# Source and target terms as columns of the value projection, and waits for constants on the next instruction

### What is the reference?

```python
# layer 0: attention by dot products, 4 heads of 64
agg = segment_sum(alpha[:, :, None] * v[src], dst)
out = (agg + x @ Wskip + bskip).reshape(N, 256) @ Wout + bout
x = _layernorm(x + layernorm(out + x) * ln_g + ln_b)

# layer 1: graph attention, 4 heads of 64
h = (x @ W).reshape(N, H, HD)
al_src = jnp.einsum('nhd,hd->nh', h, a_src)
al_dst = jnp.einsum('nhd,hd->nh', h, a_dst)
e = leaky_relu(al_src[src] + al_dst[dst], 0.2)
alpha = segment_softmax(e, dst)
out = segment_sum(alpha[:, :, None] * h[src], dst)
...
```

### What does the change do?

The two sets of small products are gone. `w1` has eight columns more, to which GpSimd copies `wa` at the start, and one product of 264 columns gives values, source terms and target terms. The source terms thus come out with the nodes on the partitions; they are kept as eight numbers a node and stored with the axes turned, four bytes at a time. `wait_alone` adds its increment only where the value is not a Python integer.

```diff
 def wait_alone(eng, sem, value):
     eng.wait_ge(sem, value)
-    eng.sem_inc(SHARED["waits_passed"], 1)
+    if not isinstance(value, int):
+        eng.sem_inc(SHARED["waits_passed"], 1)
...
-        w1 = sb("w1", [P, 2, D])
+        w1 = sb("w1", [P, 2, D + 2 * H0])
...
-        as_ = [sb(f"as{i}", [H0, 2, P]) for i in range(2)]
+        as_ = [sb(f"as{i}", [P, 2 * H0]) for i in range(2)]
...
             def pool_init(pool):
                 pool.memset(half_pow[:, :], -0.5).then_inc(s_init, 1)
-                pool.wait_ge(s_init, 1)
+                pool.tensor_copy(w1[:, :, D:D + 2 * H0], wa[:, :, :]).then_inc(s_init, 1)
+                pool.wait_ge(s_init, 2)
                 pool.wait_ge(s_w, 96)
...
             def pe_init(pe):
                 pe.wait_ge(s_w, 96)
+                pe.wait_ge(s_init, 2)
...
-                sp.dma_start(w["as1"][:, :, bass.ds(jj * P, P)], as_[tp][:, :, :]).then_inc(s_out[tp], 16)
+                sp.dma_start(w["as1"][:, :, bass.ds(jj * P, P)].rearrange("h k p -> p (h k)"), as_[tp][:, :], allow_slow_non_contiguous=True).then_inc(s_out[tp], 16)
...
                     for c in range(2):
-                        nc.tensor.matmul(pp[:, D:2 * D], x1T[:, c, :], w1[:, c, :], start=c == 0, stop=c == 1)
-                    for c in range(2):
-                        nc.tensor.matmul(pp[:, 0:H0], x1T[:, c, :], wa[:, c, H0:2 * H0], start=c == 0, stop=c == 1)
-                    for c in range(2):
-                        m = nc.tensor.matmul(pp[0:H0, P:2 * P], wa[:, c, 0:H0], x1T[:, c, :], start=c == 0, stop=c == 1)
+                        m = nc.tensor.matmul(pp[:, 0:D + 2 * H0], x1T[:, c, :], w1[:, c, :], start=c == 0, stop=c == 1)
                     m.then_inc(PE_.sem, 1)
...
-                    nc.scalar.activation(v1[tp][:, :], pp[:, D:2 * D], ACT.Copy)
-                    nc.scalar.activation(ad[tp][:, :], pp[:, 0:H0], ACT.Copy, scale=0.8)
-                    nc.scalar.activation(as_[tp][:, 0, :], pp[0:H0, P:2 * P], ACT.Copy)
-                    nc.scalar.activation(as_[tp][:, 1, :], pp[0:H0, P:2 * P], ACT.Copy, scale=0.2).then_inc(AC.sem, 1)
+                    nc.scalar.activation(v1[tp][:, :], pp[:, 0:D], ACT.Copy)
+                    nc.scalar.activation(ad[tp][:, :], pp[:, D + H0:D + 2 * H0], ACT.Copy, scale=0.8)
+                    nc.scalar.activation(as_[tp][:, 0::2], pp[:, D:D + H0], ACT.Copy)
+                    nc.scalar.activation(as_[tp][:, 1::2], pp[:, D:D + H0], ACT.Copy, scale=0.2).then_inc(AC.sem, 1)
```

More of the change, by code:

```diff
@@ L1521, in load @@
             def load(sp):
-                for a, d in ((wout, w["wout"]), (w1, w["w1"])):
+                for a, d in ((wout, w["wout"]), (w1[:, :, 0:D], w["w1"])):
                     sp.dma_start(a[:, :, :], d.rearrange("(c p) n -> p c n", p=P)).then_inc(s_w, 16)
```

### What did one profiled run look like?

How to read it: one execution, slowest core, us unless ns; L and a number is a source line. 1 busy time by engine, 2 the same in 40 slices (tenths; PEclk the granted TensorE clock), 3 DMA queues, 4 the chain that set the end, 5 groups by cost and what they waited for, 6 DMA issues and landing times. The chain is left out here.

```text
span 4209.2 us, 75724 instructions
## 1 busy us (share of the span) xinstructions
PE 3842.8 (91%) x27713; PEld 2926.6 (70%) x27714; DVE 2343.3 (56%) x4742; ACT 2062.7 (49%) x3697; POOL 589.5 (14%) x595
## 2 busy tenths in 40 slices
PE   4999969999999999599998888889979998996999
PEld 2555536666666666377777776678868887885888
DVE  7999835555555555399998898600002220002665
ACT  1555536666666666388887788500000010002554
POOL 0000001111111111100005566400000000000222
PEclk9999979999999999799999999999989998997999
DMA  2555562222222322433242332165644435554342
GB/s 66 213 228 220 212 205 96 103 84 106 103 84 96 108 88 71 167 111 107 98 169 89 102 104 88 62 182 145 146 146 150 147 128 179 145 145 152 141 145 99
DMA packets 185141, 550.29 MB, mean 131 GB/s; under 512 B 44903, under 2 KB 148529, under 8 KB 151217
## 3 DMA queue, kind: packets, MB, share of 16 engines
q1 hardware_dynamic: 184096, 540.23, 37.5%
q10 hardware_dynamic: 784, 6.55, 0.5%
HBM read 374.52 MB, written 172.19 MB: 130 GB/s over the span
## 5 line engine op out<-in xcount | busy, mean ns | idle before, releaser
L2005 PE MATMUL g_acc<-g_r,g_ct 128*128 128x256 f32 (+1 forms) x3750 | 862.9, 383 | 61.3 <-DMA g_r<-d_r 19.9
L931 ACT ACTIVATE a_sm<-a_p_t 128x1024 f32<-128x1024 f32 (+1 forms) x800 | 668.5, 836 | 370.6 <-PE a_p_t L874 370.4
L888 PE MATMUL a_p_o<-a_sm,a_v 128*64 128x128 f32 x10000 | 749.1, 281 | 85.6 <-ACT a_sumT L938 85.6
L888 PEld LDWEIGHTS a_p_o<-a_sm,a_v 128*64 128x64 f32 x10000 | 555.5, 137 | 377.1 <-issue 212.7
L2005 PEld LDWEIGHTS g_acc<-g_r,g_ct 128*128 128x128 f32 x3750 | 704.5, 192 | 161.2 <-issue 68.8
L874 PE MATMUL a_p_t<-ident,a_sm 128*128 128x128 f32 x5000 | 715.5, 281 | 41.3 <-ACT a_sm L925 26.1
L925 ACT ACTIVATE a_sm<-a_sm,a_negm 128x1024 f32<-128x1024 f32 (+1 forms) x600 | 706.8, 1178 | 85.0 <-DVE a_negm L991 84.6
L1011 DVE CUSTOM_DVE_ANT_0 a_sm<-a_p_s,a_full 128x400 f32<-128x400 f32 x800 | 429.3, 572 | 485.9 <-PE a_p_s L860 481.6
L874 PEld LDWEIGHTS a_p_t<-ident,a_sm 128*128 128x128 f32 x5000 | 559.1, 142 | 151.1 <-issue 128.0
L860 PE MATMUL a_p_s<-a_kt,a_q 64*128 64x400 f32 x1600 | 401.5, 560 | 34.2 <-DMA a_full<-d_logs 21.9
L1027 DVE SCALAR_TENSOR_TENSOR a_sm<-a_a_bc,a_al 128x3200 f32<-128x3200 f32 x100 | 355.1, 3551 | 34.0 <-DMA a_a_bc<-d_as 15.8
(11 more groups left out here) (244 smaller groups left out, 3926.7 us busy)
## 6 DMA issues: line engine op xcount, KB each, us to landing
a_mask<-d_full SPq DMA_DIRECT2D x75, 1600.0 KB, 6.8
g_ct<-d_ct SPq DMA_DIRECT2D x75, 1600.0 KB, 8.2
d_logs<-logs SPq DMA_DIRECT2D x25, 1664.0 KB, 6.9
a_full<-d_logs SPq DMA_DIRECT2D x25, 1664.0 KB, 7.5
d_ct<-ct SPq DMA_DIRECT2D x25, 1600.0 KB, 5.3
d_full<-a_full SPq DMA_DIRECT2D x25, 1600.0 KB, 5.4
a_a_bc<-d_as SPq DMA_DIRECT2D x10, 1600.0 KB, 9.6
a_q<-d_q SPq DMA_DIRECT2D x100, 64.0 KB, 2.2
```

The lines of the kernel that those rows point to most:

```text
L888: m = nc.tensor.matmul(p_o[r:r + HD, 0:P], v[:, a, (p * heads + h) * HD:(p * heads + h + 1) * HD], sm[buf][:, a * P:(a + 1) * P], start=a ...
L931: nc.scalar.activation(sm[buf][:, a_row[u] * P:a_row[u + 1] * P], p_t[u % 2][:, 0:turns[u] * P], ACT.Copy).then_inc(s_copy, 1)
L2005: t = nc.tensor.matmul(acc[par][:, 0:width], ct[par][:, a * P:(a + 1) * P], r[:, a, :], start=a == 0, stop=a == NT - 1)
```

### How fast was the old version?

| what | value |
|---|---|
| time, median of 3 runs | 4212.96 us (4205.56 to 4214.2) |
| profiled execution: time / span | 4210.95 us / 4209.2 us |
| busy share of the span: TensorE, VectorE, ScalarE, GpSimd | 91%, 56%, 49%, 14% |
| first and last start of the source terms' store (L1606), stage a0 | 731.0 and 1737.9 us |
| wide product of one tile (L1634), from its start to that of the next product | 0.96 us (695.20 to 696.16) |
| that store on the queue, 4 KB, 25 times: shortest, median, longest | 652, 710, 922 ns |
| loads of a bias as 128 pieces of four bytes (L1726), 4 times: the same | 519, 2414, 6000 ns |

### What happened to the run time?

The edit saved 1.4% of the run time.

The changed kernel takes 4147.47 us (4144.07 to 4151.75 in four runs) beside 4209.26 us for the kernel before: 62 us less, a ratio of 0.9855 with the interval 0.9843 to 0.9866. The profiled execution took 4144.07 us, with a span of 4142.3 us.

What follows compares the result with a forecast made beforehand. TensorE was taken to set the pace in the first attention stage, VectorE to be busiest in the second. From 4213 us, 23 for products and 12 for waits came off, 3 for the store went on: 4180 us, range 4152 to 4204.

Steps and rivals of the forecast that it cites:

- The direction: Whole kernel: chances 0.84 for faster, 0.06 for the same and 0.10 for slower.
- the sum: Whole kernel: 4213 - 23 - 12 + 3, about 4180 us.
- The holes on VectorE in the second stage: Second attention stage: joined waits give about 0.1 us each, 15 to 25 us on VectorE, counted as 12 us.
- the limit that the prediction feared: Second attention stage: TensorE busy for 746 us and GpSimd's norms waited for, so only 12 us counted.
- No gain for the waits in the first stage: First attention stage: TensorE busy for all 600.00 us, other engines have room; no term for waits there.
- The products taken out: First attention stage: small products leave TensorE's stream, 0.94 us a tile, 23 us over 25 tiles.
- The store in pieces: Source terms stored as 1,024 four-byte pieces a tile: costs 3 us, for the last tile's store.
- The forecast's own rival: First attention stage: store clogs the queue, 48 us against a 43 us tile; about 4430 us; slower had chance 0.10.
- the sum's two terms for columns and store: First attention stage: 23 us gained by the products taken out, 3 us lost to the last tile's store.

### Why the change gave twice what was forecast

The kernel came out at 4147 us, below the range of 4152 to 4204 us around 4180. The direction was right; the sum was 32 us less and the measured time is 62 us less. The main cause is VectorE's lone waits, those followed by an increment that nobody waits for, so that the wait is an instruction of its own: with only VectorE's waits for constants joined to the next instruction the kernel takes 48 us less, 31 us of it in the second attention stage and 13 us in the first. The columns of the value projection, with the store in four-byte pieces that came with them, gave 2 us by themselves, which is within the noise of 9 us. (The kernels run for comparison carried a run-time check of loop bounds in an earlier stage that costs 40 to 41 us; it is taken off in these numbers.)

**The holes on VectorE in the second stage: counted 12 us, measured 31.** This is the step that failed by most. The mechanism was right: a lone wait costs about 0.1 us. The prediction reckoned 15 to 25 us of holes, from three to five places for each of 50 pairs of heads, and cut that to 12, because TensorE is busy for 746 of 850 us and GpSimd is waited for. Both the number of places and the cut were wrong. The groups of VectorE in the second stage show the holes in their idle time (last column; all idle time just before the group, in us, and what ended most of it). Before:

```profile
L1027 DVE SCALAR_TENSOR_TENSOR a_sm<-a_a_bc,a_al 128x3200 f32<-128x3200 f32 x100 | 355.1, 3551 | 34.0 <-DMA a_a_bc<-d_as 15.8 <-PE a_p_o L888 7.9 <-DMA a_al<-d_ad 5.9
L1037 DVE CUSTOM_DVE_ANT_0 a_sm<-a_sm,a_mask 128x3200 f32<-128x3200 f32 x100 | 354.9, 3549 | 7.3 <-DMA a_mask<-d_full 0.9 <-issue 0.8 <-DVE a_sm L1027 0.4
...
L991 DVE TENSOR_REDUCE a_negm<-a_mx 128x1 f32<-128x2 f32 x100 | 15.4, 154 | 15.0 <-DVE a_mx L1037 0.7
...
L1706 DVE BATCH_NORM_AGGREGATE a_n_mv<-a_n_st 128x2 f32<-128x6 f32 x75 | 13.6, 182 | 10.9
...
L1789 DVE TENSOR_SCALAR a_z<-a_t,a_n_mv,a_n_rs 128x256 f32<-128x256 f32 x25 | 10.3, 412 | 17.8 <-POOL a_n_rs L1713 17.8
```

and after:

```profile
L1038 DVE CUSTOM_DVE_ANT_0 a_sm<-a_sm,a_mask 128x3200 f32<-128x3200 f32 x100 | 357.0, 3570 | 1.3 <-issue 0.6 <-DMA a_mask<-d_full 0.6
L1028 DVE SCALAR_TENSOR_TENSOR a_sm<-a_a_bc,a_al 128x3200 f32<-128x3200 f32 x100 | 354.3, 3543 | 54.1 <-PE a_p_o L889 29.4 <-DMA a_a_bc<-d_as 17.3 <-DMA a_al<-d_ad 7.3
...
L992 DVE TENSOR_REDUCE a_negm<-a_mx 128x1 f32<-128x2 f32 x100 | 15.5, 155 | 3.5
...
L1705 DVE BATCH_NORM_AGGREGATE a_n_mv<-a_n_st 128x2 f32<-128x6 f32 x75 | 13.6, 182 | 2.6
...
L1788 DVE TENSOR_SCALAR a_z<-a_t,a_n_mv,a_n_rs 128x256 f32<-128x256 f32 x25 | 10.2, 408 | 5.0 <-POOL a_n_rs L1712 5.0
```

The largest, before the reduction to the maximum, went from 15.0 to 3.5 us: 0.15 to 0.035 us at each of its 100 places. These three groups of holes (7.3, 15.0 and 10.9 us) lost 25.8 us. They are 275 places, where the prediction had 150 to 250 in all, at 0.094 us each: the price was right and the count too low. The wait for GpSimd's norm, which the prediction took as a limit, shrank with them, from 17.8 to 5.0 us. Part of the gain does come back: VectorE now waits 29.4 us for TensorE at its first long operation, where it had waited 7.9. So the limit that the prediction feared exists, and it took about 21 us out of a larger gain, not most of a small one.

The idle column does not hold the whole gain. Over the whole stage, before and then after (window, length, busy us of TensorE, its weight loads, VectorE, ScalarE and GpSimd, clock, DMA share, GB/s):

```profile
1752.90:2745.00 992.10, 859.42 (x8400) 689.42 (x8400) 871.78 (x977) 785.42 (x1368) 299.77 (x225) 0.95 0.32 112
```

```profile
1722.20:2683.30 961.10, 849.87 (x8400) 683.58 (x8400) 863.17 (x977) 785.70 (x1368) 244.35 (x225) 0.95 0.33 115
```

VectorE's idle time, the length less its busy time, fell from 120.3 to 97.9 us, which is 22.4 of the 31.0 us. The other 8.6 us are busy time, with the same 977 instructions: they overlap more (863.71 us busy with VectorE's waits alone joined, 871.06 us with the columns alone). Behind the reciprocal, for one, the long operation with the mask started 0.12 us after the reciprocal's end before and starts 0.04 us ahead of it after (at 2308.28 us in the one trace, 2255.41 us in the other).

**No gain for the waits in the first stage: counted 0, measured 13 us.** The prediction's sum has no term for them: it read TensorE's 600 busy us of 600 as a sign that the other engines have room. But in this profile a group of matmuls that is held at its wait counts as busy. The fourth group of scores of a head comes shortly after the third, behind a single transpose, and needs a bank of PSUM, the memory that TensorE writes to, that VectorE has just read. TensorE's timeline before and then after:

```profile
1019.46 0.33 PE L874 MATMUL a_p_t<-ident,a_sm 128*128 128x128 f32 x1
1019.72 1.04 PE L860 MATMUL a_p_s<-a_kt,a_q 64*128 64x400 f32 x4
1020.68 0.43 PE L888 MATMUL a_p_o<-a_sm,a_v 128*64 128x128 f32 x2
```

```profile
1006.94 0.33 PE L875 MATMUL a_p_t<-ident,a_sm 128*128 128x128 f32 x1
1007.20 0.94 PE L861 MATMUL a_p_s<-a_kt,a_q 64*128 64x400 f32 x4
1008.07 0.43 PE L889 MATMUL a_p_o<-a_sm,a_v 128*64 128x128 f32 x2
```

The group took 0.96 us to the start of the next instruction and takes 0.87 us, four times a tile: 0.36 us, and 0.44 us a tile were measured with VectorE's waits alone (from the first copy of the values to the last, over 24 tiles). Over the first stage the median from such a group's start to the next instruction was 0.97 us before and 0.87 us after, while that of the other groups of scores was 0.87 us in both; with VectorE's waits alone joined it was 0.87 us, with GpSimd's alone 0.97 us. The waits that the trace names here do not show it (12.3 us before and 12.4 us after, in eight places each): the time lies inside the length of the groups.

**The products taken out: counted 23 us, worth 29.** At the place itself, from the wide product's start to the next transpose, 1.93 us became 0.99: the 0.94 us a tile that the sum had. With the store made cheap, as rows of 32 bytes a node, the columns alone shortened the first stage by 29.1 us: 1.10 us a tile from the first copy of the values to the last, and a few us at the two ends. The kernel's time as a whole fell by 29 us, 5 us either way. Where the further 0.16 us a tile come from was not separated.

**The store in pieces: counted 3 us, cost 28 with lone waits and about 11 in the full change.** The 3 us were worked out from no row. At the end of the stage the queue waits for the store. Its own waits, before, after, and with the columns and a store of 32 bytes a node:

```profile
SPq L1610 <- DMA d_as<-a_as: 1.1, 1, 1.1
```

```profile
SPq L1613 <- DMA d_as<-a_as: 9.6, 1, 9.6
```

```profile
SPq L1613 <- DMA d_as_rows<-a_as: 1.4, 1, 1.4
```

So 1,024 pieces of four bytes take some 8 us longer to land, and the turn to the second stage grew by 8.0 us. Moving the pieces is not what takes the time: by the records of the packets all pieces of the last store had ended within 2 us of the issue, and the queue went on 11.3 us after it (3.3 us before the change). The Trainium skill, DMA: Bandwidth & Descriptors, Specifications, puts the least transfer for the full rate at 512 bytes and says that below it the engine reads, modifies and writes; the 32-byte rows lie below it too and were waited for 1.4 us, so that rule alone does not tell the two apart, and no run here shows the mechanism. The forecast's own rival, a clogged queue that ends in a slower kernel, did not come about as told, but something near it did in the run with the columns alone. Its timeline, from one such store on ("remote" is a wait that nothing in the trace ends):

```profile
1046.64 0.89 SPq L1608 DMA_DIRECT2D d_as<-a_as  x1
...
1054.94 0.94 PE L860 MATMUL a_p_s<-a_kt,a_q 64*128 64x400 f32 x4
...
1056.84 1.16 PE L1636 MATMUL a_pp<-a_w,a_x1T 128*128 128x264 f32 x4
...
1057.46 1.03 ACT L931 ACTIVATE a_sm<-a_p_t 128x1024 f32<-128x1024 f32 x1 [2.91 <-remote]
...
1058.04 0.57 DVE L1011 CUSTOM_DVE_ANT_0 a_sm<-a_p_s,a_full 128x400 f32<-128x400 f32 x1 [3.55 <-remote]
...
1058.80 1.32 PE L860 MATMUL a_p_s<-a_kt,a_q 64*128 64x400 f32 x4
```

Some eight to eleven us after the store's issue ScalarE and VectorE stand still together, VectorE for over 2 us after the scores it needs are done, and TensorE's next scores then take 1.24 us to the next instruction in place of 0.87. Over the first stage this came to 42.4 us on VectorE in 16 waits and 44.0 us on ScalarE in 14, and it is gone when only the store is changed. In the full change ScalarE has 6.3 us of it left in three waits. So the store takes 27.6 us from the columns when VectorE's waits are lone, and little beyond the 8 us at the end when they are joined: the two parts of the change measured alone give 2 and 47 us and together 62. That difference, hardly more than the noise of the times, shows in the first stage too (10.5 and 13.2 us alone, 39.4 us together), and the standstills, which the full change all but lacks, are its likely cause. In the full change the sum's two terms for columns and store, 23 less 3 us, stand against 29 less 11 us: that they agree to 2 us is luck, since both were off.

The account adds up: 29 us for the columns, 13 us for the waits in the first stage, less the 3 us by which the first stage fell short of these two (39.4 in place of 29.1 + 13.2, a remainder that is put down to the store and was not measured by itself), less 8 us at the turn, 31 us in the second stage, together 62 us. The 5 us that the rest of the profiled execution lost fit the spread of the executions: the profiled one lies 3.4 us below the changed kernel's median, the one of before 1.7 us above. With VectorE's waits alone that rest took 1461.9 us, with the columns alone 1463.4 us.

What stays open is why the standstills need VectorE's increments as well as the store. Taking away only VectorE's increments was enough; those of GpSimd and the queue did not matter (62 us less with theirs kept). What the two engines wait for is not in the trace. One rival is that they wait for their own instructions, which are read by DMA too: in the first stage 14 packets of the instruction queues took over 2 us with the columns alone and 12 in the full change, but none with the 32-byte rows and 2 before; and with VectorE's increments there are more such packets to read (93 on one of the two queues before, 76 after). But only 5 of the 30 standstills overlap such a slow packet, so this is not shown.

### What carries over to other kernels?

Count the short holes of the busiest engine by the idle column of its groups over the whole stage, place by place, before cutting the sum for what other engines might take back: 0.1 us behind a wait that stands alone was 31 us of a 992 us stage. Compare the starts of neighbours as well, since 8.6 of these 31 us were overlap that the lone waits had prevented and that no idle column shows. A TensorE that is busy for the whole of a window is not thereby the only limit; compare the distance from one group's start to the next at places where it must wait for a bank with those where it need not. And price a change of layout that turns rows into four-byte pieces by its landing, not by its issue: the issuing instruction went from 0.71 to 0.75 us (medians) while the landing grew by 8 us.

### What did the hardware show beyond that?

GpSimd's addition of a constant to 128 numbers takes 0.22 us or some 3.2 us, by what VectorE does meanwhile. GpSimd and VectorE before, in the second stage:

```profile
2314.09 0.22 POOL L1711 TENSOR_SCALAR a_n_ve<-a_n_mv 128x1 f32<-128x1 f32 x1 [0.51 <-DVE a_n_mv L1706]
...
2314.58 3.55 DVE L1027 SCALAR_TENSOR_TENSOR a_sm<-a_a_bc,a_al 128x3200 f32<-128x3200 f32 x1
2314.93 3.27 POOL L1711 TENSOR_SCALAR a_n_ve<-a_n_mv 128x1 f32<-128x1 f32 x1
```

The second one starts 0.35 us after VectorE's long operation on two inputs from the on-chip memory and ends with it. The Trainium skill, SBUF — State Buffer, Who interferes with whom, says that a VectorE instruction with two inputs there contends with a GpSimd instruction that reads there; the 3.27 us agree. All 75 of these additions are of one kind or the other, none between 0.6 and 2.5 us: 39 short and 36 long before, 53 and 22 after. So their mean fell from 1734 to 1091 ns because more of them get in before the long operation, and with VectorE's waits alone it fell to 1108 ns (52 short, 23 long). That fits the shorter wait for the norm without any edit on GpSimd; with GpSimd's waits alone joined the split was 53 and 22 as well, but the operation behind took longer and the wait shrank less.

The run-time check of loaded loop bounds, two loads a tile, cost 40 to 41 us in a stage of 25 tiles, 1.6 us a tile: in all six kernels that keep it the first store of masked logs comes at 593.4 to 595.1 us, in the two without it at 553.8 and 554.5 us.
